# Attention: SyncE begins the shift-row transfers ahead of the next item's v load

### Which function is being tuned?

```python
q = _rope((x @ w_q.T).reshape(Bc, Tc, H, D).transpose(0, 2, 1, 3))
k = _rope((x @ w_k.T).reshape(Bc, Tc, H, D).transpose(0, 2, 1, 3))
v = (x @ w_v.T).reshape(Bc, Tc, H, D).transpose(0, 2, 1, 3)
scores = jnp.einsum('bhqd,bhkd->bhqk', q, k) * SCALE
scores = jnp.where(tok_mask[None, None], scores, -jnp.inf)   # causal in blocks of 64
attn = jax.nn.softmax(scores, axis=-1)
ctx = jnp.einsum('bhqk,bhkd->bhqd', attn, v)
return ctx.transpose(0, 2, 1, 3).reshape(Bc, Tc, Cc) @ w_o.T
```

### What was edited?

SyncE's program has the two parts `spread(i, 1)` and `load_v(i + 1)` in the other order. For items 1 to 14 the four transfers of the shift rows of the item's second half, with the wait for their staging, now come ahead of the wait for the v buffer and the load of the next item's v rows. What is transferred, and every wait of every transfer, is as before.

```diff
@@ -613,9 +613,11 @@
                     sp.dma_start(early.wr_raw(), w_ra.rearrange("(c p) o -> p c o", p=P)).then_inc(early.w_loaded, 16)
                 if 1 <= i < ITEMS - 1:
                     load_head(i + 1, HI - 1)
+                if i >= 1:
+                    spread(i, 1)
+                if 1 <= i < ITEMS - 1:
                     load_v(i + 1)
                 if i >= 1:
-                    spread(i, 1)
                     store(i - 1, 1)
                 if i < ITEMS - 1:
                     spread(i + 1, 0)
```

### What did one profiled run look like?

The page is one execution under the profiler, slowest core; times in us unless marked ns, Lnnn a source line. Parts: engine busy times, 40 slices in busy tenths (PEclk is TensorE's granted clock), DMA queues, the critical chain, the costliest instruction groups (busy, mean ns, idle before and its releaser), DMA issues. The chain is left out here.

```text
span 2183.4 us, 40671 instructions
## 1 busy us (share of the span) xinstructions
PE 2042.5 (94%) x14952; PEld 1722.6 (79%) x14952; DVE 1529.1 (70%) x3465; ACT 1127.7 (52%) x2301; POOL 932.4 (43%) x1099
## 2 busy tenths in 40 slices
PE   6999976999999999879996999999999999999997
PEld 5777764777777777668886899899988899889996
DVE  6676655989888888837884666666666666666665
ACT  4434331666666666646664444444444444444443
POOL 3545531999999999878770000000000000000001
PEclk9999995999999999989996999999999999999999
DMA  6555457444454545148875101111111101111101
GB/s 209 186 171 196 144 176 189 118 132 131 120 132 119 136 115 161 39 150 301 301 270 181 44 20 54 59 54 59 54 54 59 58 20 54 54 59 58 54 20 34
DMA packets 145398, 248.21 MB, mean 114 GB/s; under 512 B 18224, under 2 KB 70512, under 8 KB 145072
## 3 DMA queue, kind: packets, MB, share of 16 engines
q1 hardware_dynamic: 135984, 220.45, 33.9%
q10 hardware_dynamic: 9216, 25.17, 3.0%
HBM read 146.31 MB, written 96.63 MB: 111 GB/s over the span
## 5 line engine op out<-in xcount | busy, mean ns | idle before, releaser
L644 POOL TENSOR_TENSOR b_p_lo<-b_prob 128x896 f16<-128x896 f32 (+2 forms) x384 | 548.9, 1470 | 77.2 <-ACT b_prob L669 77.1
L669 ACT ACTIVATE b_prob<-b_ps_second 128x512 f32<-128x512 f32 (+3 forms) x768 | 364.2, 490 | 181.7 <-PE b_ps_second L784 159.5
L1518 ACT ACTIVATE k_raw<-e_ps_h,k_b_sb 128x256 f32<-128x256 f32 x512 | 240.5, 470 | 420.3 <-PE e_ps_h L1647 420.3
L1635 PEld LDWEIGHTS e_ps_h<-k_w,f_w 128*128 128x128 f32 x3072 | 399.9, 189 | 28.2 <-issue 4.8
L1635 PE MATMUL e_ps_h<-k_w,f_w 128*128 128x256 f32 x3072 | 406.1, 281 | 5.0 <-PEq L34 4.4
L1668 PE MATMUL e_ps_y<-f_w,e_h_hi 128*128 128x512 f32 x1024 | 363.5, 395 | 0.0
L784 PE MATMUL b_ps_second<-b_qT,b_kT 128*128 128x512 f32 (+3 forms) x768 | 328.4, 429 | 18.6 <-DMA b_qT<-b_stage 17.3
L1568 DVE TENSOR_TENSOR k_raw<-k_raw,k_x_in 128x256 f32<-128x256 f32 x256 | 107.8, 421 | 304.5 <-ACT k_raw L1518 304.5
L689 DVE TENSOR_REDUCE b_pmax<-b_ps_first 128x1 f32<-128x512 f32 (+3 forms) x512 | 289.7, 587 | 39.1 <-PE b_ps_first L767 33.8
L1527 ACT ACTIVATE e_h_hi<-k_raw 128x256 fp32r<-128x256 f32 (+1 forms) x512 | 266.5, 521 | 84.6 <-DVE k_raw L1570 84.6
L95 POOL TENSOR_TENSOR e_coef<-e_mean_var,k_norm_consts 128x1 f32<-128x1 f32 x32 | 8.7, 273 | 705.7 <-DVE e_mean_var L1605 705.7
(11 more groups left out here) (155 smaller groups left out, 3492.8 us busy)
## 6 DMA issues: line engine op xcount, KB each, us to landing
qk_cols<-a_qk_sb SPq DMA_DIRECT2D x128, 256.0 KB
b_qT<-qk_cols SPq DMA_DIRECT2D x192, 128.0 KB, 3.0
b_kT<-qk_cols SPq DMA_DIRECT2D x192, 128.0 KB, 3.3
xnT_tiles<-c_xnT ACTq DMA_DIRECT2D x32, 512.0 KB, 4.2
k_w<-xnT_tiles SPq DMA_DIRECT2D x16, 1024.0 KB, 5.1
v_rows<-a_v_sb SPq DMA_DIRECT2D x32, 388.0 KB, 5.8
b_v<-v_rows SPq DMA_DIRECT2D x16, 776.0 KB, 4.6
a_x_sb<-x SPq DMA_DIRECT2D x16, 512.0 KB, 5.7
```

The costliest lines, as they stand in the source:

```text
L644: nc.gpsimd.tensor_tensor(p_lo[:, r, :w], prob[:, r, :w], high_half(r)[:, :w], ALU.subtract).then_inc(lo_ready, 1)
L669: nc.scalar.activation(prob[:, r, cols], ps_second[:, n % SB, :width(n)], ACT.Exp, scale=SCALE).then_inc(exp_ready, 1)
L1518: nc.scalar.activation(h[:, f % 2, k], ps_h[:, bank(t, f), 0:G], ACT.Gelu_apprx_tanh, bias=b1_sb[:, f:f + 1]).then_inc((h0_ready, h1_ready ...
L1635: nc.tensor.matmul(ps_h[:, b, 0:G], wts.w1[:, w_, c, cols], xT[:, u, :, x_, c], start=first, stop=False, skip_group_check=True)
```

### How long did it take before?

| | before |
|---|---|
| median of 3 runs | 2186.4 us (2184.26 to 2186.86) |
| profiled execution, own time | 2185.56 us |
| its span | 2183.4 us |
| PE busy | 2042.5 us (94%) |
| DVE busy | 1529.1 us (70%) |
| ACT busy | 1127.7 us (52%) |
| POOL busy | 932.4 us (43%) |
| `b_p_lo` on POOL, 384 instructions | 548.9 us, from 374.0 us to 947.0 us |

### What did the forecast say?

The prediction took each attention item as GpSimd's work, coupled with TensorE, plus one gap; removing fourteen waits of 1.22 us gave 2186.4 - 17 = 2169.4 us, predicted as 2169.3 us, range 2166 to 2175.

### Faster or slower?

Run time went down by 1.1%.

The changed kernel takes 2161.78 us (median, 2159.55 to 2164.28) against 2186.63 us (2184.26 to 2187.39) for the kernel before: 24.85 us less, ratio 0.9888 with a 95% interval of 0.9871 to 0.9906. The prediction was 2169.3 us with a range of 2166 to 2175: the direction was right, the gain was larger than the range allowed. One execution of the changed kernel, in its second set of runs, took 2470.3 us at a granted clock of 0.741 and is left out of every comparison here.

The account below looks back on a forecast made before the run.

Parts of the forecast that it names:

- GpSimd and TensorE bound the item, with one gap: In attention, GpSimd busy 35.83 and TensorE 35.82 of 37.00 us, about one item; the item is GpSimd's work plus one gap.
- the strongest way named to the other side: Shift rows queue behind six head transfers, the gap reappears at the next item's first scores; 2186 us (within 0.2%: 0.05).
- SyncE stands at the v buffer, and the rows leave 3.8 us late: In attention, shift transfers wait behind the v load; the new order starts them 3.8 us earlier, against a lateness of 1.4.
- 2.4 us to spare: TensorE's wait for the shift rows in each attention item should vanish with this margin.
- Fourteen times 1.22 us, and nothing added: In attention items 1 to 14, each wait of 1.22 us goes, 17.0 us in all, nearly all reaching the end.
- Perhaps 1 us if fewer idle stretches spare a clock drop: Possible extra gain of perhaps 1 us if fewer idle stretches in attention spare a clock drop.
- A little less as VectorE gets denser: In attention, the gain shrinks a little, size not given, as VectorE beside GpSimd's queue gets denser.

### Why was the prediction right in direction and too small in size?

**The cause of the measured outcome.** In the kernel before, the shift rows of each item's second half reached qT 1.4 us too late, once in each of fourteen items, and TensorE and GpSimd, the two engines that are full in attention, lost that time. Step 16, the first matmul that needs the rows, started 0.04 us after the last of them had landed and 1.37 us late on average. The changed kernel has them there 2.5 us or more ahead of it. In the thirteen items between the v loads of items 1 and 14 that took 19.76 us away (462.61 to 442.85 us), and 20.3 us of attention in the first pair of traces, of the 24.85 us by which the medians differ. The rest is taken apart below.

**"GpSimd and TensorE bound the item, with one gap": right.** After the change both are busy in all 442.85 us of the stretch. Which of the two sets the length is not shown. The gap did not turn up elsewhere, which was the strongest way named to the other side: the rows follow six head transfers at once, and they still landed 3.51 or 3.52 us after their first issue in most items.

**"SyncE stands at the v buffer, and the rows leave 3.8 us late": right, but it was not enough by itself.** The prediction also named the 776 KB that run beside the rows, and did not say that both were needed. It gave the rows 2.4 us to spare, with the landing as slow as before; they landed in 3.5 us, not 5.0, and had 3.8. With the buffer wait kept and only the v load put behind the rows, the kernel took 2160.44 us. With the wait taken away by a third v buffer and the v load left ahead, it took 2161.94 us. Either repair gives the whole gain. The landings of the four transfers, from the traces' semaphore events in items 1 to 13, lay the two parts apart:

| SyncE stands at the v buffer before the rows | v ahead of the rows | first issue to last landing | step 16 |
|---|---|---|---|
| yes (kernel before, two traces) | 776 KB | 4.60 to 5.11 us | 1.2 to 1.7 us late |
| yes | 388 KB | 3.53 to 3.76 us | 0.1 to 0.35 us late |
| yes | none | 3.53 to 3.56 us, once 3.90 | 0.3 us to spare, once 0.06 us late |
| no | 776 KB | 4.16 to 5.18 us | 2.1 to 3.2 us to spare |
| no (changed kernel, two traces) | none | 3.51 to 3.88 us | 3.45 to 3.84 us to spare |

The sum of item 2 of the kernel before: step 16 starts 3.88 us after the moment at which the v load can start. The issue of the v load takes 0.43 us, and from the first of the four transfers to step 16 pass 4.78 us with 776 KB ahead; 0.43 + 4.78 - 3.88 = 1.33 us late. With 388 KB ahead it was 0.43 + 3.76 = 4.19 in one of the later items, 0.31 us late; over the stretch an item was 0.21 us longer. The Trainium skill, DMA: Bandwidth & Descriptors, section "Queues, rings and completion order", says that on each DMA engine the descriptors of one ring are consumed in the order of the ring; by that rule small transfers stand behind the bytes put ahead of them. The traces agree where the bytes ahead take longer than the rows do by themselves: 4.60 to 5.11 us behind 776 KB against 3.53 to 3.56 us with none; 388 KB made almost no difference.

**"Fourteen times 1.22 us, and nothing added" is the step that failed.** The forecast was 2186.4 - 17.0 us, and 24.85 us were measured, 7.9 us more. The mechanism was right; three sizes were not: the price of one late item (2.3 to 3.9 us short over fourteen items), the clock falls, named with perhaps 1 us but left out of the sum (an estimated 0.6 to 2.3 us net), and the time outside attention, put at nothing (some 3 to 5 us, cause open). With the first alone put right the sum is 2165.5 to 2167.1 us, about the lower end of the stated range of 2166 to 2175; what took the time clearly below it are the other two.

**The price of a late item.** The 1.22 us are TensorE's idle time in the list of waits. The profile models the ends of matmuls, and the idle time listed is less than the shift of the work behind it. Laid side by side from v load to v load, item 2 of the two kernels starts step 16 at 5.21 us (454.03 - 448.82) and at 3.88 us (449.56 - 445.68): 1.33 us apart, where the list of waits shows 1.18.

```profile
448.82 0.38 SPq L577 DMA_DIRECT2D b_v<-v_rows  x1
...
454.03 0.50 PE L784 MATMUL b_ps_second<-b_qT,b_kT 128*128 128x512 f32 x1 [1.18 <-DMA b_qT<-b_stage]
```

and in the changed kernel:

```profile
445.68 0.38 SPq L577 DMA_DIRECT2D b_v<-v_rows  x1
...
449.56 0.48 PE L786 MATMUL b_ps_second<-b_qT,b_kT 128*128 128x512 f32 x1
```

Over items 1 to 13 step 16 is 1.37 us late on average, where the list shows 1.21. Items without a lowered clock take (462.61 - 37.21) / 12 = 35.45 us before and 442.85 / 13 = 34.07 us after, 1.38 us less. Fourteen of them are 19.3 us, not 17.0. In the second trace of the kernel before, such items take 35.56 us, 1.50 us more than 34.07, where the list shows 1.34; fourteen would be 20.9 us. Part of the shortfall is thus how far the wait itself differs from trace to trace. Two other rows of the first trace were nearer to its 1.38 us: TensorE's weight load of the same step waited 17.5 us in 13 times, 1.35 us each, and GpSimd was idle for 17.3 us in the thirteen items, 1.33 us each.

**"Perhaps 1 us if fewer idle stretches spare a clock drop": the right effect, left out of the sum.** A wait for the rows was sometimes followed by a fall of TensorE's clock to the lower of its two levels, 1.2 GHz (0.66 granted over the 5 us from 560 us), and such an item took 37.21 us, 1.76 us more than its neighbours. It came in 5 of 32 items of the old order (1, 2 and 2 in three traces) and in none of 72 items, over six traces, in which no rows were late by more than 0.4 us. The listed idle time before the five falls was 1.25 to 1.53 us, four times 1.39 or more; before the other 27 items it was 1.01 to 1.48 us, so the length of the wait alone does not tell which one is followed by a fall. The falls are worth 1.8 to 3.5 us in a trace of the kernel before. Part of it came back in the last item, where the changed kernel's clock fell earlier and TensorE stood at the lower level for longer: from the last set of shift transfers (at 907.95 us before, at 885.07 us after) to the last `b_p_lo` it took 39.05 us before and 40.23 us after. Net of these 1.2 us the falls are worth an estimated 0.6 to 2.3 us.

**What is left.** With both effects attention accounts for 20.3 us in the first pair of traces, and for 22.0 us on average (573.0 and 576.3 us against 552.4 to 553.1 us in the changed kernel and the two other repairs). The measured medians differ by 24.85 us, with an interval of about 20.5 to 28.2. So by this estimate some 3 to 5 us of the difference of the medians (24.85 less 22.0 or 20.3) lie outside attention. The traces have them mainly in the expert stage: 983.7 and 984.8 us in the two traces of the old order, 980.2 to 980.6 us in four with the rows in time, 981.3 and 981.4 us with the new order in every second item and with half of v ahead. Nothing in the change acts there, and TensorE is busy almost throughout (980.2 of 983.7 us before, 975.9 of 980.2 us after). The clock does not tell the two kernels apart there either: within that stage it stood at the lower level for 10.6 and 6.6 us in the two traces before and for 6.3 and 9.3 us in the two after. Two traces against four don't show that it hangs on the order in attention, and the longer of the two belongs to an execution 8 us above the median of its kernel; the cause stays open.

**"A little less as VectorE gets denser": not seen.** GpSimd's `b_p_lo` took 548.9 us in all before and 549.0 us after.

### What carries over to other kernels?

Where one engine issues all transfers in the order of its program, look for small, urgent ones that stand behind a wait or behind large ones, and compare the moment at which their data are ready with their first issue: here 3.9 us apart, for 16 KB. The margin is one sum of the stand, the issue and the bytes ahead, so when it is overdrawn by 1.4 us any one part that is larger than this, taken away, gives the whole gain. TensorE's listed idle time understated a late item: 1.21 us where the same item before and after, side by side and start to start, differ by 1.38 (1.34 against 1.50 in a second trace). If there is only the trace of before, compare it with the idle time of every other engine that stands still with it (1.33 and 1.35 us here) and take the largest.

### What did the runs show of the hardware?

- A stall of TensorE (1.0 to 1.5 us of listed idle time), in a stretch that is otherwise full, was followed in 5 of 32 cases by a fall of the granted clock (0.66 to 0.79 over 5 us), which cost a further 1.6 to 1.9 us. None of the 72 items whose rows were late by less than 0.4 us had one.
- Four transfers of 4 KB each took from their first issue to the last landing 4.60 to 5.11 us right behind a load of 776 KB, 3.53 to 3.76 us behind one of 388 KB, and mostly 3.51 to 3.56 us with none ahead; their issues alone take 2.41 us of SyncE. A matmul that waited for them started 0.04 us after the landing.
- An engine pair that is full repeats to the hundredth of a microsecond: the thirteen items took 442.85 us in both traces of the changed kernel, while the old order gave 462.61 and 465.78 us.
